# Two transformer stages on eight cores: activation tables loaded by hand, tables and weights issued later, fillers moved, and a new order of all engines

**Profiler page.** The page is one execution under the profiler, slowest core; times in us unless marked ns, Lnnn a source line. Parts: engine busy times, 40 slices in busy tenths (PEclk is TensorE's granted clock), DMA queues, the critical chain, the costliest instruction groups (busy, mean ns, idle before and its releaser), DMA issues.

```text
span 198.0 us, 4495 instructions; the slowest of 8 cores (192.3 to 198.0 us)
## 1 busy us (share of the span) xinstructions
PE 166.4 (84%) x1705; PEld 110.5 (56%) x1706; DVE 128.8 (65%) x273; ACT 134.9 (68%) x254; POOL 57.6 (29%) x119
## 2 busy tenths in 40 slices
PE   6999895899989999889986995567899556899964
PEld 6665463456544457567474654245656534687852
DVE  6869897458874968748966884526598423775032
ACT  2287514477679996675859657897677599784581
POOL 8977933111021580003910044500005620000000
PEclk9999998569999999999999999996999799699999
DMA  5693661000000024700030000310000003000000
GB/s 120 139 270 123 187 163 59 0 6 3 5 1 3 1 55 105 271 0 3 0 82 5 0 0 3 81 29 0 3 0 3 0 0 81 0 5 28 3 0 26
DMA packets 7982, 9.24 MB, mean 47 GB/s; under 512 B 1614, under 2 KB 6296, under 8 KB 7960
## 3 DMA queue, kind: packets, MB, share of 16 engines
q1 hardware_dynamic: 7560, 8.94, 16.6%
q10 hardware_dynamic: 400, 0.00, 0.1%
HBM read 4.99 MB, written 0.26 MB: 27 GB/s over the span
## 4 chain that ended last, share of the span: by engine, by line
PE 61%; ACT 23%; DVE 7%; issue 5%; DMA 3%; SPq 0%; ACTq 0%; DVEq 0%
PE ps L1554 7%; PE ps L1522 7%; PE ps L1251 6%; PE ps L1423 6%; PE ps L1496 4%; PE ps L1268 3%; PE ps L1396 3%; PE ps L1472 3%; PE ps L1603 3%; ACT L985 3%; PE ps L1342 2%; PE ps L1257 2%; PE ps L1568 2%; PE ps L1528 2%; ACT L857 2%
## 5 line engine op out<-in xcount | busy, mean ns | idle before, releaser
L828 POOL TENSOR_TENSOR work<-work 128x512 f32<-128x512 f32 x16 | 20.2, 1270 | 63.7 <-DVE work L1212 59.8
L928 ACT ACTIVATE pT<-ps 128x384 f32<-128x384 f32 (+1 forms) x48 | 22.6, 525 | 4.9 <-PE ps L1405 3.6
L1251 PE MATMUL ps<-mats,work 128*128 128x128 f32 x160 | 24.8, 282 | 1.1 <-ACT work L1011 0.7
L1251 PEld LDWEIGHTS ps<-mats,work 128*128 128x128 f32 x160 | 18.2, 143 | 9.4 <-issue 5.4
L1119 DVE TENSOR_REDUCE negm<-ps 128x1 f32<-128x384 f32 (+3 forms) x40 | 20.4, 564 | 4.5 <-PE ps L1348 4.5
L1268 PE MATMUL ps<-mean_w 128*128 128x128 f32 x102 | 16.6, 311 | 1.2 <-POOL mean_w L729 1.0
L1268 PEld LDWEIGHTS ps<-mean_w 128*128 128x128 f32 x102 | 15.1, 220 | 3.7 <-issue 1.8
L1195 DVE TENSOR_REDUCE ss<-work 128x8 f32<-128x512 f32 x16 | 10.9, 679 | 5.6 <-ACT work L979 5.6
L1011 ACT COPY work<-ps 128x512 f32<-128x512 f32 x16 | 9.3, 582 | 5.9 <-PE ps L1251 5.7
L1423 PE MATMUL ps<-pT,vA 128*32 128x256 f32 (+1 forms) x192 | 13.0, 377 | 0.0
L1228 DVE TENSOR_REDUCE nm<-ps 128x4 f32<-128x512 f32 x16 | 10.9, 684 | 2.4 <-PE ps L1603 2.4
(11 more groups left out here) (175 smaller groups left out, 388.4 us busy)
## 6 DMA issues: line engine op xcount, KB each, us to landing
v_cross<-v_own SPq DMA_DIRECT2D x6, 260.0 KB, 3.2
qkP<-part SPq DMA_DIRECT2D x12, 128.0 KB
wqkv<-in_wqkv SPq DMA_DIRECT2D x1, 512.0 KB
rope<-in_rope SPq DMA_DIRECT2D x1, 512.0 KB, 6.7
qkP<-in_wqkv SPq DMA_DIRECT2D x1, 512.0 KB
w<-in_w SPq DMA_DIRECT2D x1, 341.0 KB
qkP<-in_w SPq DMA_DIRECT2D x1, 341.0 KB
mats<-in_mats SPq DMA_DIRECT2D x1, 320.0 KB, 5.2
```

The lines of the kernel that those rows point to most:

```text
L828: pool.tensor_tensor(r[:, u, :], t1[:, u % 2, :], t2[:, u % 2, :], ALU.add).then_inc(f_rope, 1)
L928: act.activation(pT[:, vg % 2, 2 * odd + par, col:col + width], ps[:, st_bank(m), 0:width], ACT.Exp).then_inc(a_exp, 1)
L1251: last = pe.transpose(bank[:, P * t:P * t + P], src(t), ident)
```

**Starting point.**

| | us |
|---|---|
| median of 3 runs | 197.66 (197.59 to 198.16) |
| the profiled execution | 199.78 |
| its span, slowest core (6) | 198.0 |
| spans of the 8 cores | 192.3 to 198.0 |

**Task.**

```python
x = x + attn(_layernorm(x), Wqkv, Wo, log_xi, pi_gate_logit, e_gate_logit)
x = x + ffn(_layernorm(x), wqkv, q_scale, k_scale, wo, ln_g, ln_b, w1, b1, w2, b2)
```

```python
h = shift_token(x)                       # the upper 64 channels come from one token earlier
q, k, v = split(h @ wqkv)
q, k = l2norm(q) * qs, l2norm(k) * ksc   # divided by the norm of the head
q, k = rotary_xpos(q, k)                 # cos and sin, scaled by position
x = x + local_attention(q, k, v) @ wo    # windows of 64 that look one window back
h = (shift_token(x) normalized) * lg + lb
a, g = split(h @ w1 + b1)                # 341 columns each
x = x + (a * gelu(g)) @ w2 + b2
```

**Modification.**

1. ScalarE: `table_of(name)` loads a table set by hand if another is held. It stands ahead of `ln_rsqrt`, `rsqrt` and `exp` of a job with `LOG_EXP`, and ahead of `gelu` (before its wait for TensorE) with `GELU`.
2. GpSimd: the four sets of `f_rot` become steps of the order. Sets 0 and 1 stay ahead of the first `max_parts`, set 2 goes behind the last `max_parts`, set 3 behind job 0's rotary sums. VectorE waits for 6 products in layer 0's jobs and for 12 in layer 1's.
3. SyncE: layer 0's `load_mlp` goes from behind the packing to between `max_in` 4 and 5; layer 1's weights go from behind job 0's window transfer (`cross_v`) to behind job 1's.
4. TensorE: the two fillers behind each of the first six `scores` units go; fillers become a step, `warm`: 1 ahead of `scores` 1, 3 ahead of `scores` 4, 6 ahead of `turn_max` 2. The sharing of their bank is minded by `misc_free`.
5. New numbers in `ATT` and `STEP`. Most steps keep their place on their engine; about one in five changes it with a neighbour.

```diff
+GELU = "gelu_and_others"
-S_WARM = (2,) * 6
+WARM = (1, 3, 6)
...
+ 'load0': (7084,),
+ 'tables': (2578, 2880, 10538, 12662),
+ 'warm': (3635, 4247, 5069)}
...
-            load_mlp(0, layer_in)
-
...
+                if what == "load0":
+                    load_mlp(0, layer_in)
                 if what == "load":
                     load_second_layer()
...
-            pool.wait_ge(rope_in, 32)
-            for l in range(LAYERS):
-                for k in range(2):
-                    sc = qkscale[:, l, k, :].unsqueeze(1).broadcast_to([P, NT, FD])
-                    pool.tensor_tensor(f_rot[:, l, 2 * k], rope[:, 2 * k], sc, ALU.mult).then_inc(layer_tables, 1)
...
+            def tables(n):
+
+                l, k = divmod(n, 2)
+                pool.wait_ge(rope_in, 32)
+                sc = qkscale[:, l, k, :].unsqueeze(1).broadcast_to([P, NT, FD])
+                pool.tensor_tensor(f_rot[:, l, 2 * k], rope[:, 2 * k], sc, ALU.mult).then_inc(layer_tables, 1)
...
+                if what == "tables":
+                    tables(n)
...
             act.preload_act_table_set(LOG_EXP)
+            held = [LOG_EXP]
+
+            def table_of(name):
+
+                if held[0] != name:
+                    act.preload_act_table_set(name)
+                held[0] = name
+
...
                 if k == STEP[j]["ln_rsqrt"]:
+                    table_of(LOG_EXP)
                     ln_rsqrt(LN_LAYER + j)
                 if k == STEP[j]["gelu"]:
                     if j == 0:
                         act.wait_ge(layer_in, N_LAYER)
+                    table_of(GELU)
                     for c, (_, w) in enumerate(HCH):
...
+                        table_of(LOG_EXP)
                         act.wait_ge(f_norm2, after(f_norm2, j, i + 1))
...
                     if k == STEP[j]["exp"][w]:
+                        table_of(LOG_EXP)
                         act.wait_ge(f_shifted, after(f_shifted, j, w + 1))
...
-                        if j == 0 and u == 0:
-                            dve.wait_ge(layer_tables, N_TABLES)
+                        if u == 0:
+                            dve.wait_ge(layer_tables, 6 * (layer + 1))
...
-                if u < len(S_WARM):
-                    turned = sum(ATT["turn_max"][i] < ATT["scores"][u] for i in range(len(MAX_PIECES)))
-                    if turned:
-                        pe.wait_ge(a_maxT_sb, turned)
-                    keep_warm(S_WARM[u])
...
+                if what == "warm":
+                    misc_free((what, n))
+                    keep_warm(WARM[n])
```

The order in the stretches of which the prediction speaks, as TensorE, ScalarE and VectorE take it (- before, + after):

```diff
 TensorE, attention: scores 0
+ warm 0
  scores 1, scores 2, scores 3
+ warm 1, scores 4
  turn_max 0
- scores 4
+ scores 5
  turn_max 1
- scores 5
+ warm 2, turn_max 2
  scores 6
- turn_max 2
  scores_t 0, scores 7
 ScalarE: j1 square 3, copy_v 0 of j1
+ j1 copy_v 1, j0 ln_rsqrt
  j1 copy_qk 0
- j0 ln_rsqrt, j1 copy_v 1
  j1 copy_qk 1, j1 rsqrt 1, j0 gelu
 VectorE: j3 sin 1, j2 norm 3
- j3 sin 2
  j3 sums 2, j3 sums 3, j2 mid
+ j3 sin 2
  j3 sin 3, j3 unit 2
```

More of the change, by code:

```diff
@@ L116, in exps_before @@
     return 2 * sum(1 for one, _, js in ST_UNITS if one < vg or (one == vg and js[0] <= j))
[L119 to L146, removed]
@@ new lines @@
+ATT = {'copy_max': (4444, 4682, 5288, 6376, 6716, 7048, 8122, 9478, 10498, 11212),
+ 'copy_out': (6038, 7228, 7784, 8332, 8812, 11264, 12568, 13344),
+ 'exp': (5390, 5464, 5682, 5758, 6092, 6186, 6284, 6430, 6568, 6642, 6786, 6862, 7154, 7282, 7356, 7432, 7636, 7710,
+         7910, 7984, 8182, 8258, 8456, 8530, 8900, 8994, 9266, 9360, 9662, 9734, 9982, 10056, 10310, 10404, 10650,
+         10744, 11062, 11136, 11412, 11606, 11784, 11878, 12070, 12164, 12622, 12696, 12968, 13042),
+ 'load': (17200,),
+ 'max_in': (4698, 4986, 5368, 6456, 6796, 7386, 8204, 9558, 10578, 11292),
+ 'max_parts': (3802, 4012, 4860, 5650, 6022, 6676, 7794, 8912, 9590, 10358),
+ 'maxima': (3566, 3672, 3778, 3882, 3988, 4080, 4174, 4294, 4412, 4504, 4598, 4716, 5256, 5376, 5496, 5562, 5628,
+            5746, 5866, 5932, 6282, 6400, 6520, 6586, 6730, 6822, 7004, 7124, 7246, 7338, 7458, 7650, 7814, 8030,
+            8124, 8242, 8366, 8458, 8578, 8770, 8888, 9054, 9222, 9448, 9566, 9660, 10094, 10214),
+ 'normalize': (6208, 7578, 7958, 8696, 8982, 12398, 13098, 13514),
+ 'o_copy': (9168, 13780),
+ 'o_turn': (9082, 13694),
+ 'o_wo': (9254, 13864),
+ 'out': (6124, 7422, 7872, 8540, 8896, 12312, 12702, 13428),
+ 'scores': (3468, 3636, 3700, 3938, 4248, 4402, 5148, 5348, 5404, 5642, 6040, 6332, 6644, 6908, 7160, 7312, 7728,
+            7916, 8280, 8414, 8772, 9126, 9340, 9892),
+ 'scores_t': (5292, 5586, 5998, 6168, 6470, 6688, 7056, 7204, 7538, 7772, 8082, 8324, 8814, 9182, 9562, 9776, 10154,
+              10514, 10964, 11248, 11648, 11932, 12356, 12832),
+ 'turn_max': (4380, 4618, 5070, 6310, 6530, 6886, 8058, 9414, 10292, 11022),
+ 'values': (5864, 5950, 6556, 6746, 6968, 7114, 7594, 7682, 8146, 8234, 8638, 8724, 9952, 10038, 10206, 10918, 11756,
+            11844, 12136, 12412, 12976, 13064, 13150, 13236),
+ 'x1': (9382, 13996),
+ 'x_center': (9476, 14090),
+ 'x_rsqrt': (9816, 14456),
+ 'x_square': (9604, 14222),
+ 'x_var': (9688, 14308),
+ 'load0': (7084,),
+ 'tables': (2578, 2880, 10538, 12662),
+ 'warm': (3635, 4247, 5069)}
@@ L315 @@
 UNITS_DVE, UNITS_POOL = (2, 3), (0, 1)
 BANKS_QK, BANKS_S, BANK_T, BANK_O, BANK_G, BANK_A = (0, 1), (2, 5), 3, 4, 6, 7
-MISC = [(what, n) for _, what, n in steps() if what in ("turn_max", "out")]
+MISC = [(what, n) for _, what, n in steps() if what in ("turn_max", "out", "warm")]
 def build(nc, d, out):
```

309 lines of the change are left out of this document (154 added, 155 removed).

**Predicted.** ScalarE's table loads bound the second half, TensorE at its lower clock 33.0 to 43.4 us. Savings 9.0 + 9.0 + 1.6 + 1.3 + 1.5 = 22.4 off 197.66 gave 175.3 us; range 172 to 178, with rivals 171 to 182.

**Outcome.** Change in run time: -10.3%.

The changed kernel ran in 177.24 and 177.61 us where the kernel before took 197.6 to 198.2 us: a ratio of 0.897, with a 95% interval of 0.893 to 0.901. (Two further executions, at 184.7 and 185.0 us, and one of before at 209.4 us were disturbed and are left out here.) The profiled execution took 177.24 us with a span of 175.5 us, so 22.5 us of span less than before. The forecast was 175.3 us.

The account below looks back on a forecast made before the run.

Parts of the forecast that it names:

- (a): Jobs 1 and 2, 118.1 to 134.75 us: six table loads go and the clock no longer falls; 9.0 us won.
- (b): Jobs 2 and 3, 151.9 to 168.96 us: six loads go, 0.4 counted against later sine products; 9.0 us won.
- (c): The tail: two table loads go, partly replaced by waits for the variance matmul and fillers; 1.6 us won.
- (d): Job 0's gelu: its table load, placed ahead of the wait, is hidden in TensorE's gap; 1.3 us won.
- something else takes over: Jobs 1 to 3: only half of 15.4 us comes out, the clock falling as before; 183 us, chance 0.22.
- The new order: Order outside the attention: swapped neighbours neither add nor remove work; bounds -2 to +2 us, taken as 0.
- The attention: Six fillers ahead of piece 2's turn at 30.93 us hold the clock; bounds -1.9 to +3.6, taken 1.5 us.
- Rival 3: Attention: fewer fillers between score units let the clock fall earlier; 179.7 us, chance 0.10.
- the sign that the prediction named: Attention: a clock of 0.5 before 31 us would show the forecast wrong.
- The weights: SyncE: earlier issue of maxima transfers cancels their later turn within 0.5 us; layer 1's later load costs 0.
- rival 2: Job 2's first projection: layer 1's weights land late, so it starts 2 us later; 177 us, chance 0.09.
- Rotary tables later: GpSimd: two table sets leave the stretch ahead of the first split maxima, which come 0.4 us earlier at most.

Follow-up runs that it names:

- e1: The kernel before with the hand-written table loads as the only change: 178.99 us, ratio 0.898.
- e12: The changed kernel with each gelu load issued behind the wait for the first gate product: 178.05, 179.19 and 179.23 us.
- e4: The changed kernel with the old fillers, two behind each of the first six score units, none ahead of piece 2's turn: 178.1 and 179.5 us.
- e11: The changed kernel without its ten fillers of the attention stage: 179.55 us.
- e5: The changed kernel with all four sets of GpSimd's rotary tables ahead of the first split of the maxima: 177.98 us, ratio 0.898.
- e6: The changed kernel with layer 0's MLP weights ahead of the first maxima transfer and layer 1's ahead of job 1's window transfer: 180.23 us, ratio 0.911.
- e3: The changed kernel with the old step numbers; hand-loaded tables, GpSimd's sets, weights and fillers stay as changed: 178.6, 179.2 and 180.3 us.
- e9: The changed kernel run again unaltered, on another chip: 176.99 us, ratio 0.891.
- e7: The changed kernel with ten more table loads ahead of the last job's Ln: 191.42 and 192.29 us.

**Why the prediction was right, and where it missed.**

**The loads, (a), (b), (c).** Right in mechanism: 7 loads of 1283 ns are left, none at an Ln or Exp behind another, the gaps of 2.3 to 2.8 us are gone, gate products 2.76 to 2.86 us. Against the slowest core of before (136.0 us behind the projection) e1 has 115.2, 20.8 less; the prediction's (a) to (d) sum to 20.9, 21.3 without the 0.4 that (b) counts against the new order. That the sum comes so close is in part luck. Between gates 0 and gates 1, where 8.8 were counted, e1 wins 7.8 (33.9 us become 26.1); between gates 2 and gates 3, where 2.4 were counted, it wins 3.1. The 0.9 that is missing in (a) lies behind job 1's second output projection, in e1 and in the changed kernel alike: from its end to the gates (a) leaves 5.8 us, and the chain of waits of the changed kernel shows 6.7 (its longer pieces):

```profile
115.53 1.90 PE ps L1509 x16
117.79 1.41 DVE work L1230 x4
119.20 0.79 DVE ss L1234
121.31 0.49 ACT kT L1019
122.83 0.87 PE ps L1616 x32
```

The string that bounds the gates there is VectorE's sine products (L1230) and the lower bound on the norms (L1234), ScalarE's root and copies, then a turn, the scores (L1616) and another turn on TensorE; GpSimd's rotary sums, which (a) followed, are not on it. The rival "something else takes over" falls: TensorE takes over, at 91%, but at 2.4 GHz, and of the time counted only that 0.9 is missing.

**(d), the hidden gelu load**: 1.3 predicted, 1.2 shown by e12 in job 0.

**The new order: the step that failed.** Taken as 0 (and 0.4 against it in (b)). Held against e1, the changed kernel loses 1.4 us in the jobs: 0.4 up to gates 0, 0.6 between gates 1 and gates 2 (25.0 us against 24.3), 0.4 between gates 2 and gates 3. It is the order: the rest stays at 116.6 or 116.7 us with the old fillers, without fillers, with the tables in front and with the weights early (e4, e11, e5, e6), and goes back to about 115.3 plus the wait for weights with the old order (e3). For the 0.6 us, VectorE's timelines of core 4 point to the swap that the prediction named, the sine products of unit 2 behind the residual add. The residual add and the sine products behind it in the changed kernel, then in e1:

```profile
142.43 0.42 DVE L1176 TENSOR_TENSOR oN<-cur,ps 128x256 f32<-128x256 f32 x1 [0.34 <-PE ps L1509]
142.77 1.41 DVE L1230 TENSOR_TENSOR work<-ps,f_rot 128x256 f32<-128x256 f32 x4
...
145.25 0.41 DVE L1171 TENSOR_TENSOR oN<-cur,ps 128x256 f32<-128x256 f32 x1
145.58 0.75 DVE L1225 TENSOR_TENSOR work<-ps,f_rot 128x256 f32<-128x256 f32 x2
```

Four products stand behind it in place of two, and from the residual add to gates 2 pass 6.7 us in place of 5.8; ahead of it the new order wins 0.3. The delay runs over the norms to ScalarE's root and copies, and not through the last rotary sum, as (b) had it with its 0.4. This swap was not undone alone, and which ones cost the other 0.8 us is not shown.

**The attention: the term was mis-sized.** 1.5 predicted, 3.1 between the slowest cores, 2.5 between the median ones. The mechanism was the named one: fillers at the turn of piece 2 hold the clock (e11: 2.6 us without them), and the bound of 3.6 holds. What I missed is that the four edits need each other. Undo any one, and by the medians of the table more than half of the 2.5 us is lost: the old fillers cost 1.6, the tables in front 1.5, the weights early 1.6, the old order 1.7. These are single profiled executions; the times bear out the order, the weights and, by 0.5 to 2.5 us, the fillers, and leave the tables open (e5). Each of the first three makes TensorE wait 1.0 to 2.6 us at one spot of its own, on most cores, and on two (e6) to five (e4, e5) of eight cores the clock falls there, in e3 on four, so their costs don't add up. Rival 3 (the clock falls earlier) is what these variants show. The change itself escapes it on seven of eight cores: the sign that the prediction named, a clock of 0.5 before 31 us, shows on core 4 alone, from 18 to 20 us, far ahead of the moved fillers, and not at all in e9.

**The weights: the second step that failed.** I let the earlier issue of the maxima cancel against their later turn, "within 0.5". By e6 the weights issued ahead of them cost 0.7 to 1.1 us on a core that keeps its clock, and over 2 us of time. Layer 1's weights late: 0 as predicted in the new order; rival 2 appears in e3 with 2.07 us.

**Rotary tables later**: 0 to 0.4 predicted, since VectorE would set the pace; the first turn alone comes 0.7 us later in e5, and 1.5 us of projection are lost on e5's median core, by way of the turn and the clock, though the time shows less than 1.

**The sum.** 22.4 against 22.5 of span agrees by luck, better than its terms: attention too small by 1.6, jobs too large by 1.5 (20.9 against 19.4). And the step from span to time missed. The profiled execution of before was 2.1 us above the median of the runs, and I took the whole saving off the median. Part of what made it slow were falls of the clock in its slowest core (attention 62.0 us against a median of 59.3, rest 136.0 against 134.7), and these were in the saving. By the medians of the runs the change is worth 20.2 us (21.6 on the chip of e9), in the median core 20.6 us. That puts the time at 177.4 us, inside the range of 172 to 178, and not at 175.3.

**Open.** By the table above the new attention (56.8) with the jobs in the old order (115.2) would make 172.0 us in the median core, 1.4 less than the changed kernel. It needs the early load of layer 1, or e3's wait comes back. It was not tried.

**What to carry to other kernels.**

When ScalarE alternates between a gelu and Ln/Exp, count the table loads by line: where Ln and Exp each reload, loading one joint set by hand ahead of the wait takes the loads off the path, and here that alone gave 19.5 of 20.6 us. A small transfer that the next matmul waits for should not stand in SyncE's queue behind weights: three issues of them cost over 2 us here, partly by way of the clock. Size such an edit on the median core, not on the slowest one of a profile, and where TensorE's clock hangs on a gap, judge edits together, since any one of them can open the gap again.

**What the runs showed of the hardware.**

- Ten table loads without work between them took 12.88 us, 1.288 us each: no cost beside the load itself.
- The same idle gap does not always end in a lower clock. A wait of 2.12 us for GpSimd at 16.7 us was followed by a granted clock of 0.50, the 1.2 GHz level, on core 4 of the changed kernel, and by 1.00 on core 7 of the same run, which had waited 2.13 us. Behind the gap of 2.24 to 2.60 us in e11 all eight cores were at the lower level, and behind 0.49 us in e9 none.
- The gate products have three durations: 2.76 to 2.86 us at the upper level, 4.54 us in job 1 of before, where the level falls within them (granted 1.00 from 134 to 135 us, 0.70 in the next microsecond, 0.50 in the two behind), and 5.30 us in e7, where it is low from their first matmul on the earlier trace rows. So on that core the fall came not in the gap of 2.41 us but some 0.6 us after TensorE had begun again (an estimate from the 0.70).
- At the gates of jobs 1 and 2 of before the fall goes with the gap on every core: behind idle times of 2.39 to 2.41 us the twelve products took 4.3 to 4.5 us, in six cases of six; behind 0.18 to 1.20 us they took 2.86 to 3.21 us, in the other ten.
- GpSimd's four small casts (L798) take 0.60 us on one core of the changed kernel, 1.06 on another and 1.54 on a third of the same run, and TensorE's waits behind them are none, 0.66 and 2.12 us, though they run the same program.
